# Order of the first loads in a linear-attention and sparse-feed-forward kernel: x before the weights, constants last

## The edit

Order of the first loads and of the first two blocks.

SyncE's program asks for x0, two small constants, x1 to x3 and x4; x5, x6 and x7 each wait for a weight to land; the other constants wait for all of wv. GpSimd's program asks for the first three pairs of q and k weights when x1, x2 and x3 have landed, and for the others right after; wv and wo are asked for one piece at a time, after the clamps of the first block. The sum of the router weights moves from the start of VectorE's program to period LAG_W. Roots of x run one tile ahead of the copies, and x4 to x7 are normalised and transposed two in a period in the first two periods instead of one in a period in four. Six q and k products of the second block stand ahead of the v products of the first.

```diff
 def dense_of(u):
-    if blk == 0:
-        order = [(kind, 0, p) for p in range(8) for kind in "qk"]
-        order += [("v", 0, tt, half) for tt in range(4) for half in range(2)]
-        return order[6 * t:6 * t + 6]
+    if blk < 2:
+        qk = [[(kind, b, p) for p in range(8) for kind in "qk"] for b in range(2)]
+        v = [[("v", b, tt, half) for tt in range(4) for half in range(2)] for b in range(2)]
+        order = qk[0] + qk[1][0:6] + v[0]
+        for i in range(3):
+            order += qk[1][6 + 4 * i:10 + 4 * i] + v[1][2 * i:2 * i + 2]
+        return (order + v[1][6:8])[6 * u:6 * u + 6]
...
+def x_of(u):
+    if u < 4:
+        return ((4, 5), (6, 7), (), ())[u]
+    return (u + 4,) if u + 4 < NTI else ()
...
             load_x(0)
             e.dma_start(out=identb[:], in_=c_identb[:, :]).then_inc(ld_ident, 16)
-            load_x(1)
-            load_x(2)
-            for dst, src in ((wrbc, wr_in), (triu, c_triu), (identf, c_identf), (low, c_low)):
-                e.dma_start(out=dst[:], in_=src[:, :]).then_inc(ld_const, 16)
-            for dst, src in ((tiles, c_tiles), (iota, c_iota)):
+            e.dma_start(out=triu[:], in_=c_triu[:, :]).then_inc(ld_ident, 16)
+            for n in range(1, 4):
+                load_x(n)
+            load_x(4)
+            for n in range(5, 8):
+                e.wait_ge(ld_wk[(0, 1, 3)[n - 5]], 16)
+                load_x(n)
+            e.wait_ge(ld_wv, 128)
+            for dst, src in ((wrbc, wr_in), (identf, c_identf), (low, c_low), (tiles, c_tiles), (iota, c_iota)):
                 e.dma_start(out=dst[:], in_=src[:, :]).then_inc(ld_const, 16)
             e.dma_start(out=idpc[:], in_=c_idpc.rearrange("a (c i) -> a c i", i=2)).then_inc(ld_const, 16)
-            for n in range(3, 7):
-                load_x(n)
...
         def gpsimd_program(e):
             for p in range(8):
+                if p < 3:
+                    e.wait_ge(ld_x[p + 1], 16)
                 e.dma_start(out=wq[:, p, :, :], in_=awq[p].rearrange("a (k e) -> a k e", k=8)
                             ).then_inc(ld_wq[p], 16)
...
-            for k in range(8):
-                e.dma_start(out=wv[:, k, :], in_=awv[k]).then_inc(ld_wv, 16)
-            for k in range(8):
-                e.dma_start(out=wo[:, k, :], in_=awo[k]).then_inc(ld_wo, 16)
+            def load_vo(i):
+                if i < 8:
+                    e.dma_start(out=wv[:, i, :], in_=awv[i]).then_inc(ld_wv, 16)
+                else:
+                    e.dma_start(out=wo[:, i - 8, :], in_=awo[i - 8]).then_inc(ld_wo, 16)
...
                         clamp(key)
+                        if key[1] == 0:
+                            load_vo(phi_no(key))
...
             for n in range(4):
-                x_stats(n + 1)
+                if n < 3:
+                    x_stats(n + 1)
                 x_normal(n)
-                if n == 0:
-                    e.wait_ge(ld_const, 16 * 7)
-                    e.tensor_reduce(nsumw[:], wrbc[:], AX.X, ALU.add, negate=True)
-                    e.drain()
...
+                if u == 0:
+                    x_stats(4)
...
+                if u == 0:
+                    x_stats(6)
...
+                if u == LAG_W:
+                    e.wait_ge(ld_const, 16 * 6)
+                    e.tensor_reduce(nsumw[:], wrbc[:], AX.X, ALU.add, negate=True)
+                    e.drain()
...
+            x_rstd(0)
             for n in range(4):
-                x_rstd(n)
+                if n < 3:
+                    x_rstd(n + 1)
                 x_spread(n)
```

More of the change, by code:

```diff
@@ L87, in ring_order @@
         g = dense_of(u)
-        n, w = u + 4, u - LAG_W
+        w = u - LAG_W
         order += g[0:1]
@@ L95, in ring_order @@
             order.append(("wo", w, 1))
-        if n < XT_PE:
-            order.append(("xt", n))
+        order += [("xt", n) for n in x_of(u)[0:1] if n < XT_PE]
         for t in first_of(u):
@@ L100, in ring_order @@
         order += g[4:6]
+        order += [("xt", n) for n in x_of(u)[1:2] if n < XT_PE]
     return order
@@ L552, in sync_program @@
                     k_transpose(j + 1)
-                if n + 3 < NTI:
+                if 8 <= n + 3 < NTI:
                     load_x(n + 3)
@@ L558, in sync_program @@
                     load_residual(z + 1)
-                if XT_PE <= n < NTI:
-                    x_transpose(n)
+                for i in x_of(u):
+                    if i >= XT_PE:
+                        x_transpose(i)
                 if u == T + LAG_Y:
@@ L739, in x_transpose @@
                 if n == 0:
-                    e.wait_ge(ld_ident, 16)
+                    e.wait_ge(ld_ident, 32)
                 claim(("xt", n))
@@ L1066, in tensor_program @@
             for u in range(NPER):
-                n, j, w, y = u + 4, u - LAG_J, u - LAG_W, u - LAG_Y
+                j, w, y = u - LAG_J, u - LAG_W, u - LAG_Y
                 g = dense_of(u)
@@ L1090, in tensor_program @@
                     out_product(w, 1)
-                if n < XT_PE:
-                    x_transpose(n)
+                for i in x_of(u)[0:1]:
+                    if i < XT_PE:
+                        x_transpose(i)
                 for t in first_of(u):
@@ L1102, in tensor_program @@
                     dense(key)
+                for i in x_of(u)[1:2]:
+                    x_transpose(i)
             score_row(NTI - 1)
@@ L1469, in vector_program @@
             for n in range(4):
-                x_stats(n + 1)
+                if n < 3:
+                    x_stats(n + 1)
                 x_normal(n)
-                if n == 0:
-                    e.wait_ge(ld_const, 16 * 7)
-                    e.tensor_reduce(nsumw[:], wrbc[:], AX.X, ALU.add, negate=True)
-                    e.drain()
             for u in range(NPER):
-                n, j, w, z, y = u + 4, u - LAG_J, u - LAG_W, u - LAG_Z, u - LAG_Y
+                j, w, z, y = u - LAG_J, u - LAG_W, u - LAG_Z, u - LAG_Y
                 g = dense_of(u)
                 now = 0 <= j < NTI
+                if u == LAG_J:
+                    e.wait_ge(ld_ident, 32)
                 if now:
@@ L1493, in vector_program @@
                     phi(key)
+                if u == 0:
+                    x_stats(4)
                 if FIRST_PICK <= u <= LAST_PICK:
                     one_hot(0, range(4 * (u - FIRST_PICK) + 2, 4 * (u - FIRST_PICK) + 4))
-                if n < NTI:
+                for n in x_of(u)[0:1]:
                     x_normal(n)
@@ L1512, in vector_program @@
                     row_copy(y)
-                if n + 1 < NTI:
-                    x_stats(n + 1)
+                for n in x_of(u)[1:2] if u < 2 else x_of(u + 1):
+                    x_stats(n)
                 for key in g[3:4]:
                     phi(key)
+                for n in x_of(u)[1:2]:
+                    x_normal(n)
                 for t in first_of(u):
@@ L1526, in vector_program @@
                     ranks(0, po[:, 400:400 + T])
-                for key in g[4:6]:
+                for key in g[4:5]:
+                    phi(key)
+                if u == 0:
+                    x_stats(6)
+                for key in g[5:6]:
                     phi(key)
@@ L1730, in scalar_program @@
             e.wait_ge(v_init, 1)
+            x_rstd(0)
             for n in range(4):
-                x_rstd(n)
+                if n < 3:
+                    x_rstd(n + 1)
                 x_spread(n)
             for u in range(NPER):
-                n, j, w, z = u + 4, u - LAG_J, u - LAG_W, u - LAG_Z
+                j, w, z = u - LAG_J, u - LAG_W, u - LAG_Z
                 g = dense_of(u)
@@ L1739, in scalar_program @@
                     ao_rstd(z)
-                if n < NTI:
-                    x_rstd(n)
+                for n in x_of(u)[0:1]:
+                    if u:
+                        x_rstd(n)
                 if u == 29:
@@ L1747, in scalar_program @@
                     evacuate(key)
+                if u == 0:
+                    x_rstd(4)
                 if 0 <= z < NTI:
@@ L1759, in scalar_program @@
                     ao_copy(w, 1)
-                if n < XT_PE:
-                    x_spread(n)
+                for n in x_of(u)[1:2]:
+                    x_rstd(n)
+                for n in x_of(u)[0:1]:
+                    if n < XT_PE:
+                        x_spread(n)
                 if now:
```

## The computation

```python
# layer norm, causal linear attention, residual; then a routed block on 512 of 2048 tokens
h = layernorm(x)                                   # x: (16, 2048, 1024)
q, k, v = phi(h @ Wq.T), phi(h @ Wk.T), h @ Wv.T   # phi = elu + 1, 16 heads of 64
o = num / max(den, eps)                            # S += k v^T, z += k, num = S q, den = z q, token by token
x = x + layernorm(o @ Wout.T)
y = layernorm(x)
idx = top_k(y @ w_router, 512)                     # in each sequence
s = y[idx]
a = s + attention(rmsnorm(s))                      # causal softmax
x = x + layernorm(y.at[idx].set(a + ffn(rmsnorm(a))))
```

## Where the time went without the edit

| what | value |
|---|---|
| time, median of 3 runs (lowest, highest) | 1147.69 us (1146.36, 1156.21) |
| profiled execution: time, span of the slowest core | 1146.93 us, 1145.4 us |
| spans of the 8 cores | 1130.4 to 1145.4 us |
| TensorE busy | 1020.7 us, 89% of the span |
| VectorE, ScalarE, GpSimd busy | 712.2, 407.4, 317.6 us |
| chain that ended last: TensorE, VectorE, DMA | 79%, 6%, 4% |
| transfer engines' busy share in the first four fortieths of the span | 90% or more in three, 60% in the fourth |

### One profiled run, no edit

The page is one execution under the profiler, slowest core; times in us unless marked ns, Lnnn a source line. Parts: engine busy times, 40 slices in busy tenths (PEclk is TensorE's granted clock), DMA queues, the critical chain, the costliest instruction groups (busy, mean ns, idle before and its releaser), DMA issues.

```text
span 1145.4 us, 22101 instructions; the slowest of 8 cores (1130.4 to 1145.4 us)
## 1 busy us (share of the span) xinstructions
PE 1020.7 (89%) x6806; PEld 487.2 (43%) x6806; DVE 712.2 (62%) x1367; ACT 407.4 (36%) x925; POOL 317.6 (28%) x550
## 2 busy tenths in 40 slices
PE   0599999999999999999795849899988999999993
PEld 0244444444444444444342323344445444444441
DVE  2454788999999999987686766622642512112653
ACT  1233454454454444445343411255145311111000
POOL 6021233333333333338353434002000032201110
PEclk9999999999999999999897978799989999999997
DMA  9993456555546455358858314201710099801311
GB/s 181 211 157 86 115 123 166 117 136 155 138 122 157 111 141 129 94 126 177 157 107 193 93 39 97 52 1 30 119 20 1 13 152 152 126 1 40 145 56 55
DMA packets 131311, 122.77 MB, mean 107 GB/s; under 512 B 98688, under 2 KB 98944, under 8 KB 131200
## 3 DMA queue, kind: packets, MB, share of 16 engines
q1 hardware_dynamic: 108768, 74.67, 26.4%
q0 software_dynamic: 22432, 46.69, 22.9%
HBM read 111.29 MB, written 21.05 MB: 116 GB/s over the span
## 4 chain that ended last, share of the span: by engine, by line
PE 79%; DVE 6%; DMA 4%; issue 4%; POOL 2%; ACT 2%; DVEq 1%; SPq 1%; ACTq 0%; POOLq 0%
PE pd L788 17%; PE ff L1042 13%; PE pd L779 9%; PE pd L755 8%; PE ff L1060 7%; PE fd L921 4%; PE fd L1024 2%; DMA oT<-oo 2%; PE fd L931 2%; DMA idpc<-c_idpc 2%; PE pat L800 2%; PE sc L976 1%; PE sc L981 1%; PE pS L838 1%; PE po L828 1%
## 5 line engine op out<-in xcount | busy, mean ns | idle before, releaser
L589 POOL TENSOR_SCALAR ee<-ee 128x512 bf16<-128x512 bf16 x128 | 90.6, 708 | 357.2 <-ACT ee L1644 357.1
L1042 PE MATMUL ff<-qT,w_sb 128*128 128x512 bf16 x704 | 153.2, 380 | 0.0
L1644 ACT ACTIVATE ee<-pd 128x512 bf16<-128x512 f32 x128 | 76.5, 597 | 192.6 <-PE pd L788 188.5
L755 PE MATMUL pd<-wo,oT 128*128 128x512 bf16 x512 | 127.9, 395 | 12.4 <-DMA oT<-oo 12.4
L788 PE MATMUL pd<-xT,wq 128*128 128x512 bf16 x512 | 123.7, 385 | 7.7 <-DVE qT L1219 6.0
L788 PE MATMUL pd<-xT,wk 128*128 128x512 bf16 x512 | 122.3, 382 | 0.3 <-issue 0.3
L779 PE MATMUL pd<-wv,xT 128*128 128x512 bf16 x512 | 120.9, 380 | 0.6 <-DVE qT L1219 0.4
L1042 PEld LDWEIGHTS ff<-qT,w_sb 128*128 128x128 bf16 x704 | 69.0, 98 | 83.0 <-issue 1.1
L1430 DVE TENSOR_TENSOR act<-ff,sil 128x512 bf16<-128x512 f32 x44 | 30.3, 691 | 114.3 <-PE ff L1042 114.3
L1231 DVE TENSOR_TENSOR at_sb<-pat,triu 128x768 bf16<-128x768 f32 (+1 forms) x96 | 82.1, 855 | 6.0 <-PE pat L800 6.0
L755 PEld LDWEIGHTS pd<-wo,oT 128*128 128x128 bf16 x512 | 50.7, 100 | 76.3 <-issue 21.0
(11 more groups left out here) (167 smaller groups left out, 1631.8 us busy)
## 6 DMA issues: line engine op xcount, KB each, us to landing
w_sb<-w POOLq DMA_DIRECT2D x66, 256.0 KB, 6.9
x_sb<-x_in SPq DMA_DIRECT2D x32, 512.0 KB, 5.1
xr<-x_in SPq DMA_DIRECT2D x32, 512.0 KB, 6.6
out<-xr SPq DMA_DIRECT2D x32, 512.0 KB, 5.5
wq<-awq POOLq DMA_DIRECT2D x8, 256.0 KB, 23.0
wk<-awk POOLq DMA_DIRECT2D x8, 256.0 KB, 25.0
wv<-awv POOLq DMA_DIRECT2D x8, 256.0 KB, 42.3
wo<-awo POOLq DMA_DIRECT2D x8, 256.0 KB, 53.3
```

Of the source, the lines that this page charges most:

```text
L589: e.tensor_scalar(ee[:, m % 3, :], ee[:, m % 3, :], 1.0, 0.0, ALU.min, ALU.max).then_inc(g_min, 1)
L755: r = e.matmul(dst[:], oT[:, k * 128:(k + 1) * 128], wo[:, k, half * 512:half * 512 + 512], start=(k == 0), stop=(k == 7))
L1042: r = e.matmul(dst[:, i, :], w12[:, w % W12_SLOTS, k, :], qT[:, b, k, :], start=(k == 0), stop=(k == 7))
L1644: e.activation(ee[:, m % 3, :], ring_bank(key)[:], ACT.Exp).then_inc(a_exp, 1)
```

## Measured

Faster: a run takes 0.64% less time than it did.

The changed kernel took 1144.34 us (median of 15 runs), beside 1153.35 us (median of 15) for the kernel before in the same runs; the ratio is 0.9936, with a 95% interval of 0.9907 to 0.9966. That is some 7 us faster (0.0064 x 1150), a third of the 21 us that were forecast. This ratio and all later ones leave out the runs in which the cores of one die ran at a lower granted clock and took some per cent longer, which the medians of 15 hold.

What follows compares the result with a forecast made beforehand. The prediction took TensorE to be bound by its start; 1147.7 - 24 for the earlier start + 3 for weights and statistics, with a little more for transposes waiting for v, made 1127 us, range 1118 to 1138.

Steps and rivals of the forecast that it cites:

- the start: TensorE's first projection, held at 44.57 us by constants in front of VectorE, would start near 20 us, 24 us earlier.
- The 3 us taken off for weights and statistics: First block's q and k products: weight supply barely matching use, and VectorE waiting for x4 to x7, give back 3 us.
- The named way to no gain: Loads in clamp order starve TensorE until wv lands near 78 us; time stays at 1146 us; within 1% had 0.11.
- the rest shifts with the start: After the first projection TensorE hardly stops, 90% busy or more nearly to the end, so an earlier start shifts most.

## Afterwards

### Why the prediction was wrong

Forecast: the start, held up by constants in front of VectorE, comes 24 us earlier; the supply of weights and the statistics of x4 to x7 take 3 us back; the rest of the program shifts with the start; 1127 us, range 1118 to 1138. Measured: 1144.34 us, 0.64% (some 7 us) under the kernel before, with an interval of 0.34% to 0.93%.

**The start was right.** The first projection came at 20.53 us instead of 44.57 in the profiled core, and 22.9 us earlier in the median of the eight cores (20.2 against 43.05).

**The 3 us taken off for weights and statistics came out at about 2, by another way.** The first 22 products took 46.3 us after (20.53 to 66.86) and 44.8 before (44.57 to 89.38) in the profiled cores; in the medians of the eight cores the gain had gone from 22.9 to 20.8 us when the 23rd product began (66.7 against 87.6). TensorE waited for no q or k weight, and VectorE for no tile of x between 20 and 67 us. What grew is TensorE's wait for clamps on VectorE (2.2 and 0.9 us in all, 0.7 and 0.4 before), which now handles two tiles of x in each of the first two periods. The named way to no gain, waiting for wv until 78 us, did not happen either: wv was there at 59.1 us. With the old order of products TensorE waited 2.8 us for it. So the sum held up to here: 20.8 us of the 21 that were forecast.

**The step that failed was that the rest shifts with the start.** The prediction read that TensorE hardly stops after its first projection, and moved all of it forward. The gain was 8.7 us when the first output product (the first with wo) began, 100.0 against 108.7 us in the medians of the eight cores, and stayed about that until the last v product (576.0 against 584.5). So 12 us were lost between 66 and 100 us, to two tiles that came late. TensorE stood still there for 10.1 us in the changed kernel, and was busy for 20 of the 30 us from 66 to 96 instead of 29. It came back at a granted clock of 0.50 in 80 to 85 us, half of full speed, where eight matmuls took 3.57 us instead of 1.9. The stop and these matmuls are some 11.8 of the 12 us.

**The main cause is two things that TensorE needs at 70 us and that are asked for behind the constants.** One is x8, the ninth tile of x: VectorE takes its statistics ahead of the clamp of a k product, its last step on that product, for which TensorE waits. Before, x8 was asked for at 51.2 us, 33 us before its statistics. The change, which holds all later loads behind the wait for wv and nine loads of constants, asked for it at 65.8 us, and it landed at 78.4: TensorE had moved forward by 22.9 us, and x8's request back by 14.6. The other is the transposed first k tile, which the attention of the first tile needs, asked for at 68.9 us, behind x8 to x10. Before, the k transposes were issued at 80.13 us, and the first attention that needs them came at 94.9. The change brought them forward by 11.2 us, half of TensorE's 22.9. The two were told apart by moving them. With x8's load alone ahead of the constants TensorE stood still for 9.8 us, for the k tile; with x8's statistics taken later and every load as it was, for 11.8 us, for the k tile; with the k transposes alone ahead, for 13.5 us, for the product behind x8. With both ahead the stop was 2.8 us, and the kernel took 1135.13 us beside 1149.74 for the kernel before, a ratio of 0.9876 (0.9822 to 0.9929); the first output product came at 91.8 us.

**What the first theory after the result got wrong.** The profile of the changed kernel shows one releaser, x8, and it was taken for the cause. A tile that is late, but lands before an engine that is held up for another comes to it, is not seen in the chain: the k tiles were there by 82.9 us, just before TensorE came to the product that needs them at 84.33. They became the wait when x8 was taken out.

**Why x8 and the k tiles take so long once asked for.** In the kernel with both moved ahead the first k transpose was asked for at 58.46 us, when no other request of SyncE's was open, and landed 16.2 us later, about when the last piece of wo did (57.5 us plus some 17); in the kernel before, a k transpose took about 4 us, at 80 us. What moved on the two queues of that kernel from 62 to 70 us, GpSimd's with wo (q0) and SyncE's with the k transposes alone (q1), shows the reason (packets, MB, share of 16 engines):

```profile
q0 software_dynamic: 575, 1.05, 96.3%
q1 hardware_dynamic: 471, 0.12, 12.6%
```

The transfer engines were full, and the queues moved nearly one packet for one, of 2 KB for wo and of 256 bytes for the k tile, so that wo took nearly nine times the bytes. The Trainium skill, "DMA: Bandwidth & Descriptors", section "Queues, rings and completion order", says that a transfer engine takes turns between its queues, one packet at a time. The trace agrees as far as these counts go; whether what the profile counts as packets are the page's, no run here shows. The same holds for x8 in the changed kernel: from 68 to 72 us SyncE's queue moved 364 packets with 0.11 MB, mostly rows of the constants that stand ahead of x8, beside 337 packets with 0.61 MB of wo. No packet of 4 KB, the size of x8's, starts on that queue between 67.6 and 72.4 us. So the order on SyncE and the stream of weights act together. What each of them is worth alone stays open: a kernel with wo asked for after the k tiles would tell, and there is no measured time of one.

### What to carry to other kernels

When a start is brought forward, go through what each later product needs up to the point where transfers fall idle, and read for each when it is asked for and when it lands: here a start 23 us earlier met two tiles that were asked for only at 66 and 69 us. Loads that are put "last" push back all that stands behind them on the same engine: x8 was asked for 14.6 us later than before. If removing the one wait that the profile shows leaves the time as it was, look for something else that lands about when that wait ends, and take both away in one run.

### What the runs showed of the hardware

A transposing DMA of one k tile took 16.2 us from issue to landing while weights were streaming in, and about 4 us in the kernel before, when no weights were. Its issue blocks as well: the second k transpose held SyncE for 11 us in the kernel with x8 and the k tiles ahead (the row below, from its timeline), so that the constants behind it were asked for only at 71.3 us. Later in the same kernel, with no weights streaming in, such an issue took 1.26 us.

```profile
60.13 11.03 SPq L530 DMA_TRANSPOSE kk<-kT  x1
```

A stop of 10 us on TensorE cost more than itself. These are stretches of 5 us of the changed kernel, with the granted clock as the last column but two:

```profile
70.00:75.00 5.00, 0.86 (x4) 0.20 (x2) 0.00 (x0) 0.59 (x1) 0.00 (x0) 1.00 1.04 233
75.00:80.00 5.00, 0.00 (x0) 0.00 (x0) 1.36 (x3) 0.00 (x0) 0.00 (x0) 0.52 1.32 251
80.00:85.00 5.00, 4.03 (x20) 1.76 (x20) 1.60 (x4) 0.77 (x3) 0.00 (x0) 0.50 0.73 186
85.00:90.00 5.00, 5.00 (x46) 2.57 (x43) 2.90 (x8) 1.39 (x3) 0.00 (x0) 0.96 0.01 3
```

The granted clock is 1.00 in the row in which TensorE stopped (at 70.86 us), 0.52 and 0.50 (1.2 of 2.4 GHz) in the next two, in which it stood still and then worked again from 80.97 us, and 0.96 in the row from 85 us, with TensorE busy throughout. The first eight matmuls of the changed kernel, at 20.53 us, took 3.58 us too, while the granted clock reads 1.00 from 20 to 25 us: the granted clock does not show every slow stretch.
